# A hand-over between two programs dissolved: attention and the last stages of a perceiver layer in one block

### Which function is being tuned?

```python
def reference(x, ctx, w_q, w_kv, w_out, b_out, ...):   # x (32, 64, 256), ctx (32, 1601, 192), 16 heads of 64
    x = x + xattn(layernorm(x), ctx)     # cross-attention: softmax(q k^T / 8) v, heads joined, @ w_out + b_out
    x = x + mix(layernorm(x))            # token shift, k, v, r = shifted inputs @ Wk, Wv, Wr; a decaying recurrence
                                         # over the 64 tokens; (sigmoid(r) * wkv) @ Wo + bo
    x = x + relu(layernorm(x) @ w1 + b1) @ w2 + b2      # width 1024
    return x
```

### Which lines change?

Both stages become one block, without a barrier. Buffers are placed by hand at fixed addresses, so that those of the last stages lie over those of the attention that are free by then; `x`'s buffer serves the attention as well, and the last stages' PSUM tiles are named views of the attention's. New waits guard each reuse. During the last batch the value weights, the output weights and head pairs 0 and 1 are loaded and split. The last four products stand between the first `v` and `y`. Mixing weights are split in three parts instead of one, after head pairs 8, 9 and 10, and `x`'s first chunks are loaded earlier.

```diff
@@ SyncE
+            def load_values():
+                sp.wait_ge(ct_b_done, 2 * NB)
+                sp.dma_start(wva_raw, w_kv[0:P, INNER:2 * INNER].rearrange("c (j r d) -> c j r d", r=2, d=DH)).then_inc(wv_in, 16)
+                for r in range(2):
...
+            def load(n):
+                c, j = divmod(n, HP)
+                if n == 0:
+                    sp.wait_ge(wv_lo_done, 3)
+                elif n == 1:
+                    sp.wait_ge(o_lo_done, 1)
+                elif n < 4:
+                    sp.wait_ge(moved[0], NB // SPB * (SPP // 4) * MOVES)
+                else:
+                    sp.wait_ge(o_lo_done, n - 2)
...
             def body(r, first, last):
...
                         move(n * PPB - 1, 1, False)
+                    if ends:
+                        load_values()
...
                     move(n * PPB, 0, begins)
+                    if ends:
+                        load(0)
+                        sp.wait_ge(nat_done, 2 * NB)
+                        sp.dma_start(wo_raw, w_out.rearrange("(j p) n -> p j n", p=P)).then_inc(wo_in, 16)
...
             passes(sp, body)
+            for n in range(1, 5):
+                load(n)
             move(NB * PPB - 1, 1, False)
             store(NB - 1, 0)
+            load(5)
+            sp.wait_ge(wo_lo_done, 1)
+            load_x(0)
+            load_x(1)
+            for n in range(6, 9):
+                load(n)
             store(NB - 1, 1)
...
+            load(9)
+            for half in stored:
+                sp.wait_ge(half, 16 * G * NB)
             for m in range(4):
                 sp.dma_start(square[:, m, :, :], squares[m, :, :].rearrange("(k p) n -> p k n", p=P)).then_inc(sq_in, 16)
@@ ScalarE, before each step of the last batch (u = 0 to 7), and after it
+                    if ends and u == 1:
+                        value_weights()
+                    if ends and u == 4:
+                        o_hi(0)
+                    if ends and u == 5:
+                        out_weights()
+                    if ends and u == 7:
+                        o_hi(1)
+                    step(r, j, first)
...
-            value_weights(); hi(0); hi(1); out_weights(); decays(); hi(2); at(0); at(1); hi(3); hi(4); at(2); hi(5); mix_weights()
+            last_share(0); last_high(0); at(0); last_share(1); at(1); o_hi(2); last_high(1); o_hi(3); at(2); last_share(2); last_high(2); at(3)
+            o_hi(4); last_share(3); o_hi(5); last_high(3); at(4); o_hi(6); last_share(4); at(5); o_hi(7); decays(); at(6); o_hi(8); mix_weights(KEY)
+            at(7); o_hi(9); at(8); mix_weights(RECEPTANCE); o_hi(10); at(9); mix_weights(VALUE); out_mix_weights(); o_hi(11); at(10)
@@ VectorE, after the steps of the last batch, and after it
+                    if last and j == SB:
+                        value_weights()
+                    if last and j == SB + 2:
+                        value_weights_lo()
+                    if last and j == SB + 5:
+                        o_lo(0)
+                    if last and j == SB + 7:
+                        o_lo(1)
...
+            last_out(0); at(0); out_weights_lo(); at(1); o_lo(2); last_out(1); at(2); o_lo(3); last_out(2); at(3); o_lo(4); o_lo(5); last_out(3); at(4)
+            o_lo(6); at(5); last_out(4); mix_shares(); o_lo(7); at(6); o_lo(8); at(7); mix_weights_lo(KEY); o_lo(9); at(8); mix_weights_lo(RECEPTANCE)
@@ TensorE, after the last batch
-            v(0); v(1); v(2); y(0); y(1); v(3); v(4); y(2); v(5); y(3); v(6); y(4); v(7); y(5); v(8); y(6); y(7); v(9); y(8)
+            v(0); v(1); last_product(0); y(0); v(2); last_product(1); y(1); v(3); y(2); last_product(2); v(4); y(3); v(5); last_product(3)
+            v(6); y(4); v(7); y(5); v(8); y(6); y(7); v(9); y(8)
```

More of the change, by code:

```diff
@@ L14 @@
+import math
 import numpy as np
@@ L403, in attend_batches @@
     MOVES = 16 * G * G
+    NC, CT = 4, TOK // 4
+    CB, CTT = CT // NQ, CT // P
+    HP = NH // 2
+    KB = DM // P
+    WIDTH = w1.shape[1]
+    FB = WIDTH // P
+    W = 2 * NQ
+    RAW, HIDS = 3, 3
+    PADQ = NQ + 1
+    LN, REC = 2 * CTT + 5, 7
+    KEY, VALUE, RECEPTANCE = 0, 1, 2
+    TURNS = [(0, 0), (0, 1), (0, 2), (1, 0), (0, 3), (1, 1), (1, 2), (1, 3)]
+    shared = resid[:, :, :].rearrange("p t d -> p (t d)")
     with ExitStack() as ctx:
-        sb = lambda name, shape, dt=F32: ctx.enter_context(nc.sbuf_tensor("p2_" + name, shape, dt))
@@ new lines, in attend_and_finish @@
+        hid_hi, hid_lo = ([split[1][:, (2 * n + i) * CT:(2 * n + i + 1) * CT] for n in range(HIDS)] for i in range(2))
+        hid = [raw0[:, n * CT:(n + 1) * CT] for n in range(HIDS)]
+        wva_raw = raw0[:, 0:INNER].rearrange("p (j r d) -> p j r d", r=2, d=DH)
+        wvb_raw = raw0[:, INNER:INNER + HP * DH].rearrange("p (j d) -> p j d", d=DH)
+        low_half, high_half = resid[:, 0:TT // 2, :].rearrange("p t d -> p (t d)"), resid[:, TT // 2:TT, :].rearrange("p t d -> p (t d)")
+        wo_raw = low_half.rearrange("p (j n) -> p j n", n=DM)
@@ L426, in attend_batches @@
+        square = high_half.rearrange("p (m k n) -> p m k n", k=KB, n=DM)
+        w1_raw, w2_raw = high_half.rearrange("p (k n) -> p k n", n=WIDTH), high_half.rearrange("p (f n) -> p f n", n=DM)
         scores = pb("scores", [P, 2048])
         acc = [pb(f"acc{i}", [P, 512]) for i in range(2)]
+        cols = [pb(f"cols{i}", [P, CT]) for i in range(2)]
+        sums = [scores[:, i * 512:(i + 1) * 512] for i in range(2)]
+        mixes = {KEY: scores[:, 1024:1536], RECEPTANCE: scores[:, 1536:2048], VALUE: acc[0][:, :]}
@@ L549, in _ @@
             passes(sp, body)
+            for n in range(1, 5):
+                load(n)
             move(NB * PPB - 1, 1, False)
             store(NB - 1, 0)
-            store(NB - 1, 1)
-            for s in stored:
-                sp.wait_ge(s, 16 * G * NB)
+            load(5)
[4 more added lines that the diff above has]
+                load(n)
+            store(NB - 1, 1)
+            sp.dma_start(channel[:, :, :], channels).then_inc(ch_in, 16)
+            sp.dma_start(b1_col[:, :], b1_cols).then_inc(ch_in, 16)
+            for n, v in enumerate((b_out, bo, b2)):
+                sp.dma_start(bias[:, n, :], v.partition_broadcast(P)).then_inc(b_in, 16)
+            load(9)
+            for half in stored:
+                sp.wait_ge(half, 16 * G * NB)
+            for m in range(4):
+                sp.dma_start(square[:, m, :, :], squares[m, :, :].rearrange("(k p) n -> p k n", p=P)).then_inc(sq_in, 16)
+            for n in range(10, 17):
+                load(n)
+            sp.wait_ge(sq_lo_done, 13)
+            sp.dma_start(w1_raw, w1.rearrange("(k p) n -> p k n", p=P)).then_inc(w1_in, 16)
+            for n in range(17, 27):
+                load(n)
+            sp.wait_ge(w1_lo_done, 1)
+            sp.dma_start(w2_raw, w2.rearrange("(f p) n -> p f n", p=P)).then_inc(w2_in, 16)
+            load(27)
+            sp.wait_ge(w2_lo_done, 1)
+            load_x(2)
+            load(28)
+            load_x(3)
+            for n in range(29, NC * HP):
+                load(n)
+            out_v = out.rearrange("(t b) q d -> (b q) t d", b=P // NQ)
+            for c in range(NC):
+                for half in range(2):
+                    sp.wait_ge(z_added, 2 * c + half + 1)
+                    tiles = slice(c * CTT + 2 * half, c * CTT + 2 * half + 2)
+                    sp.dma_start(out_v[:, tiles, :], resid[:, tiles, :]).then_inc(out_stored, 16)
+            sp.wait_ge(out_stored, 2 * NC * 16)
         @block.gpsimd
@@ L613, in _, with add_bias, to_x, to_mixed @@
                 low(STEPS + j - LAG, j % 4)
+            pool.wait_ge(o_done, STEPS)
+            identity(nc, pool, ident, ident_done)
+            nc.gpsimd.memset(bits(xnT_hi[:, :, :, 0:1]), 0.0).then_inc(pads_zero, 1)
+            nc.gpsimd.memset(bits(xnT_lo[:, :, :, 0:1]), 0.0).then_inc(pads_zero, 1)
+            for o in range(KB):
+                nc.gpsimd.memset(ek[o][:, :, 0:1], 0.0).then_inc(pads_zero, 1)
+                nc.gpsimd.memset(ekv[o][:, :, 0:1], 0.0).then_inc(pads_zero, 1)
+            def add_bias(c, which, done):
+                tiles = resid[:, c * CTT:(c + 1) * CTT, :]
+                row = bias[:, which:which + 1, :].broadcast_to([P, CTT, DM])
+                nc.gpsimd.tensor_tensor(tiles, tiles, row, ALU.add).then_inc(done, 1)
+            def to_x(c):
+                pool.wait_ge(x_in[c], 16)
+                if c == 0:
+                    pool.wait_ge(b_in, 3 * 16)
+                add_bias(c, 0, x_biased)
+            def to_mixed(c):
+                pool.wait_ge(xn_done, (turn_of(0, c) + 1) * CTT)
+                add_bias(c, 1, mixed_biased)
+            def to_fed(c):
+                pool.wait_ge(xn_done, (turn_of(1, c) + 1) * CTT)
+                add_bias(c, 2, fed_biased)
+            to_x(0); to_x(1)
+            nc.gpsimd.memset(decay[:, :, :, :], 1.0).then_inc(decay_done, 1)
+            pool.wait_ge(decay_done, 1)
```

(129 more changed lines are left out.)

526 lines of the change are left out of this document (203 added, 323 removed).

### What did one profiled run look like?

One profiled execution on the slowest core, in us unless ns is written; L12 is line 12 of the kernel. 1 busy time (PEld: TensorE's weight loads), 2 busy tenths in 40 slices (PEclk: granted clock), 3 DMA queues, 4 the chain that ended last, 5 costly groups with the idle time before them and its releaser, 6 DMA issues. The chain is left out here.

```text
span 2431.5 us, 44077 instructions
## 1 busy us (share of the span) xinstructions
PE 2304.4 (95%) x13696; PEld 2106.3 (87%) x13696; DVE 1834.9 (75%) x3672; ACT 1547.7 (64%) x2690; POOL 1601.7 (66%) x796
## 2 busy tenths in 40 slices
PE   4968999999999999999999999999999999589999
PEld 3647999999999999999999999999999998478888
DVE  7766777777777777777777777777777776379884
ACT  4655666666666667667667666666666765355444
POOL 1005888888888888888888888888888875211111
PEclk9979999999999999999999999999999999799999
DMA  5866877888888888888888888888888875686000
GB/s 156 245 181 161 198 193 195 199 202 203 199 199 198 198 199 200 199 203 200 200 198 200 199 199 198 198 198 196 203 200 197 199 183 130 161 203 175 16 9 27
DMA packets 384511, 438.94 MB, mean 181 GB/s; under 512 B 81600, under 2 KB 355392, under 8 KB 384448
## 3 DMA queue, kind: packets, MB, share of 16 engines
q1 hardware_dynamic: 384448, 438.14, 73.4%
HBM read 167.42 MB, written 52.43 MB: 90 GB/s over the span
## 5 line engine op out<-in xcount | busy, mean ns | idle before, releaser
L569 POOL TENSOR_TENSOR p_pt_lo<-p_landed,p_pt_hi 128x768 fp32r<-128x768 f32 (+1 forms) x512 | 1006.9, 1989 | 337.8 <-ACT p_pt_hi L639 337.8
L832 PE MATMUL p_acc<-p_nat,p_pt_hi 128*128 128x384 f32 x3072 | 906.6, 361 | 17.5 <-POOL p_pt_lo L569 12.5
L834 PE MATMUL p_acc<-p_nat,p_pt_lo 128*128 128x192 f32 x3072 | 777.5, 253 | 0.0
L816 PE MATMUL p_scores<-p_ct_hi,p_q_hi 128*128 128x512 f32 (+2 forms) x2048 | 705.9, 348 | 28.9 <-DVE p_ct_hi L789 18.4
L675 ACT ACTIVATE p_prob<-p_scores,p_negmax 128x800 f32<-128x800 f32 (+1 forms) x512 | 471.8, 928 | 396.6 <-DVE p_negmax L754 396.1
L816 PE MATMUL p_scores<-p_ct_hi,p_q_lo 128*128 128x512 f32 (+2 forms) x2048 | 703.5, 347 | 0.0
L832 PEld LDWEIGHTS p_acc<-p_nat,p_pt_hi 128*128 128x128 f32 x3072 | 579.8, 189 | 27.8 <-POOL p_pt_lo L569 12.1
L834 PEld LDWEIGHTS p_acc<-p_nat,p_pt_lo 128*128 128x128 f32 x3072 | 589.0, 192 | 0.0
L639 ACT ACTIVATE p_pt_hi<-p_landed 128x768 fp32r<-128x768 f32 x512 | 405.0, 839 | 180.4 <-PE p_acc L836 141.8
L816 PEld LDWEIGHTS p_scores<-p_ct_hi,p_q_hi 128*128 128x128 f32 x2048 | 391.4, 191 | 77.4 <-issue 18.9
L762 DVE STREAM_TRANSPOSE turned<-p_prob 128x1536 f32<-128x1536 f32 x256 | 452.8, 1769 | 0.0
(11 more groups left out here) (194 smaller groups left out, 3057.7 us busy)
## 6 DMA issues: line engine op xcount, KB each, us to landing
p_landed<-turned SPq DMA_DIRECT2D x2048, 104.0 KB, 2.2
shared<-in_ctx SPq DMA_DIRECT2D x128, 288.0 KB, 4.9
o_scratch<-shared SPq DMA_DIRECT2D x256, 96.0 KB, 2.7
qk_scratch<-p_out_a SPq DMA_DIRECT2D x16, 1024.0 KB, 5.7
p_raw<-o_scratch SPq DMA_DIRECT2D x32, 512.0 KB, 4.4
p_stage<-qk_scratch SPq DMA_DIRECT2D x31, 512.0 KB, 3.9
p_stage<-qk_scratch SPq DMA_DIRECT2D x62, 256.0 KB, 4.3
p_stage<-in_ctxT SPq DMA_DIRECT2D x31, 401.0 KB, 4.6
```

What stands on the lines that cost most here:

```text
L569: nc.gpsimd.tensor_tensor(pt_lo[:, t0:t1, :, :], by_tile(slot, t0, t1), bits(pt_hi[:, t0:t1, :, :]), ALU.subtract).then_inc(pt_lo_done, 1)
L816: last = nc.tensor.matmul(scores[:, S0 + lo:S0 + hi], w, x, start=m == 0, stop=m == len(terms) - 1)
L832: nc.tensor.matmul(acc[k % 2][:, 0:2 * DC], pt_hi[:, t, :, :].rearrange("p i x -> p (i x)"), x[:, t, :], start=t == 0, stop=False, skip_gr ...
L834: nc.tensor.matmul(acc[k % 2][:, 0:DC], pt_lo[:, t, :, :].rearrange("p i x -> p (i x)"), x[:, t, 0:DC], start=False, stop=False, skip_grou ...
```

### How long did it take before?

| | |
|---|---|
| time, median of 3 runs | 2428.96 us (2428.94 to 2431.0) |
| profiled execution | 2433.28 us |
| its span in the trace | 2431.5 us |
| TensorE matmul busy | 2304.4 us (95%) |
| VectorE, ScalarE, GpSimd busy | 1834.9, 1547.7, 1601.7 us |
| busy of TensorE by tenths of time, 2050 to 2130 us | 7.03, 7.03, 5.44, 5.46, 0.00, 3.93, 5.90, 8.96 of 10 us each |
| load of one head pair (`p_raw<-o_scratch`) | 4.4 us from issue to landing |

### What was predicted before the run?

The prediction took TensorE to bound the kernel almost everywhere except at the hand-over from attention to the last stages, where the change acts. Its terms, 39 - 16 - 3 - 4 = 16 us less, gave 2413 us, range 2398 to 2424.

### Did it help?

New time over old: 0.9954, so close to no change.

The changed kernel takes 2417.8 us (median of 7 runs, 2416.72 to 2423.59), the kernel before 2428.96 us (7 runs, 2427.3 to 2436.44): a ratio of 0.9954, with a 95% interval of 0.9939 to 0.997. That is 11.2 us less. The profiled execution took 2417.59 us.

The account below looks back on a forecast made before the run.

Parts of the forecast that it names:

- What is removed behind the last product: From the last product's end to the projection's first addition: about 28 us where 67.4 stood, 39 us less.
- The wait for the mixing squares: Behind the last product: the squares may be loaded only after the last store, a wait of about 11 us.
- The waits on loads in the last batch: Value weights and head pair 1, loaded behind groups of 16 moves, each hold a step back some 8 us, 16 together.
- VectorE's added work: In the last batch: VectorE's additional work may cost 3 us more.
- The drain: The last group of moves, queued behind three head loads, was to cost about 4 us.
- The other side: Every blocking load wait (value weights, pairs 0 and 1, squares) twice as long, using up the 39 us: 2435 us; slower 0.05.

### Why was the prediction right, and where its terms were off?

The forecast was 2413 us (2398 to 2424) and faster; measured were 2417.8 us, 11.2 us less than before where 16 us were forecast. The trade that it described, a shorter stretch behind the last product against a longer last batch and drain, is what happened. Of its terms the loads in the batch were put nearly twice too high, VectorE's work far too low, and the reason given for the longer drain was not the one that the trace shows. The misses partly cancelled, so the total came out nearer than its parts, and that is luck.

The main cause of the outcome is a trade. Once the two stages are one block, the barrier, the loads of the weights and the first six head pairs no longer stand between the last product and the first addition of the projection: that stretch falls from 67.4 to 30.3 us, 37.1 us less. But the changed kernel does part of that work in the last batch, where the kernel before keeps TensorE busy for 51.33 of 51.38 us. From the first to the last of its eight steps' exponentials (steps 8 to 15 in the loop) it takes 72.0 us, 20.6 more, and the drain of the four products 41.6 for 35.8. So 37.1 - 20.6 - 5.7 = 10.8 us, with 277.3 for 277.1 us behind it 10.6, are left. The price in the batch is shown by two runs that differ only in where that work and its loads stand. Both take the last products in a row, with no work for TensorE between them. With the splits left in the batch the kernel took 2430.4 us, no less than the kernel before on its chip (2429.7); with the same splits made by ScalarE and VectorE during the last products instead, it took 2411.0 us, 18.7 us below the kernel before. Between the two the batch fell from 70.6 to 51.3 us, while the drain grew by 0.8 and the stretch behind it by 3.4 us. What the work between the products is worth by itself is not shown as cleanly: the kernel with the splits in the batch and the products in a row also loaded five head pairs later, behind the squares, and its ScalarE waited 8.0 us for two of them.

Step by step:

- **What is removed behind the last product** was forecast at 39 us and measured at 37.1. The wait for the mixing squares, which may be loaded only after the last store, was forecast at 11 us and is 10.28:

```profile
2115.59 3.14 SPq L740 DMA_DIRECT2D resid<-in_squares  x4
...
2126.35 0.91 ACT L962 ACTIVATE p_now_hi<-resid,p_channel 128x256 fp32r<-128x256 f32 x2 [10.28 <-issue]
```

  Loaded early, they made the stretch 6.4 us shorter and the kernel 2413.2 us.

- **The waits on loads in the last batch** were forecast at twice 8 us and cost 4.9 + 3.8 = 8.7 us. The first wait is there: ScalarE waits 8.00 us for the value weights behind 16 moves that take SyncE 10.3 us to issue (forecast 11.1), and step 9 is 7.8 us late. But the load alone is not worth that: issued ahead of the moves, it brought step 9 forward by only 4.9 us, as VectorE's six memsets (3.5 us) then end last. The second, for head pair 1, lasts 5.57 us and makes step 15 late by 3.8 us and not 8, since step 14 was already late for VectorE.

- **VectorE's added work** was forecast at 3 us and is the term that failed most: its memsets keep step 9 late by 2.9 us with the load out of the way, step 11 is 4.4 us late and step 14 is 3.6 us late, 10.9 us together; VectorE idles only 0.7 + 0.8 us in such a step. Its split of head pair 0 was also dearer than elsewhere, 4.5 us and not 1.9, because GpSimd works at the same time (below).

- **TensorE's scores** were in no term: steps 10 and 12 are 0.9 and 0.5 us late, and in both VectorE's second maximum comes that much later because it waits for scores (1.17 and 1.20 us, 0.7 in a step on time). The granted clock was 0.67 and 0.78 there and 1.00 in a step on time, each time after a step in which TensorE had idled, 5.3 and 1.8 us. By windows, steps 10, 12 and, on time, 13:

```profile
2009.69:2017.88 8.19, 7.12 (x31) 6.35 (x31) 4.62 (x10) 5.24 (x9) 5.45 (x3) 0.67 0.22 50
2029.57:2037.37 7.80, 6.73 (x31) 5.91 (x31) 5.67 (x13) 5.50 (x10) 3.89 (x2) 0.78 0.94 255
2037.37:2044.64 7.27, 7.27 (x47) 6.84 (x46) 5.66 (x13) 5.96 (x9) 3.89 (x2) 1.00 0.64 144
```

- **The drain** was forecast 4 us longer, because the last moves stand behind three head pair loads; it is 5.7 us longer, but not for that. The last moves do come late, issued from 2076.82 us on behind a load that waits for VectorE's low part of head pair 1. No engine waits for them: the third product's split begins when the product before it releases it. What is long is the start, where VectorE makes that low part after the last step and TensorE stands still for 8.5 us, to 2075.10, and then takes 4.21 us, at a granted clock of 0.50, for the 9 matmuls of `v(1)`; another such product later, at 1.00, takes 2.07. From there to the last product it is never idle. From the timelines of VectorE, SyncE and ScalarE, and the second line from the chain that ended last:

```profile
2072.48 2.56 DVE L1201 TENSOR_TENSOR p_split<-p_raw,p_split 128x512 fp32r<-128x512 f32 x1
2075.10 4.21 PE p_cols L1436 x9
...
2076.82 10.29 SPq L633 DMA_DIRECT2D p_landed<-turned  x16
...
2090.51 1.58 ACT L883 ACTIVATE p_pt_hi<-p_landed 128x768 fp32r<-128x768 f32 x2 [2.79 <-PE p_acc L1409]
```

  That the size was nearly right is chance.

- **The other side**, every blocking wait twice as long, did not come; the squares took what was forecast, pair 1 less. The 2435 us that the prediction gave for it also don't follow from its own terms: 16 - 8 - 8 - 11 = -11 us would be 2440.

Together: 16 forecast, - 1.9 behind the last product, + 7.3 for the loads, - 7.9 for VectorE, - 1.4 for the scores, - 1.7 in the drain, makes 10.4 us; the ledger's 10.6 differ by rounding, by 0.2 us at the end and by the 0.4 us by which step 9 was late in the kernel before as well.

The terms of the batch do not simply add, and the runs show it. With VectorE's two low parts given to GpSimd, steps 11 and 14 were on time, and the kernel took 2416.8 us all the same, since step 12 took 10.3 us behind GpSimd's new work and step 15 waited 9.26 us for head pair 1. With the load of pair 1 ahead of the moves the last exponential came 5.0 us sooner after that of step 8 and the kernel took 2416.4 us, for ScalarE then waited 7.2 us for moves in the drain. The load of the value weights gave its time back (2412.1 us): it went into a gap of the queue, and the moves behind it began at 1991.30 as they had at 1991.37.

### What carries over to other kernels?

Work brought forward over a barrier should go where the engines that do it idle. In a steady stage that keeps one engine full, two other engines that look 59 and 77% busy can have little slack for it when each step passes through both: here the batch took 19.3 us more for work that, done during the last products, made the drain 0.8 us and the stretch behind it 3.4 us longer. An in-order list that blocks on a load inherits everything ahead of that load in the issuing queue, so a load that a busy engine waits for goes ahead of a long group of transfers if its space is free; but look at what the group itself releases. Add up such a change by stretches between marks that both traces share; each stretch then tells a price, and the sum must meet the measured time. Then look in each stretch for the wait that the forecast named, as a size that fits doesn't show its cause.

### What did the runs show of the hardware that was not expected?

VectorE's and GpSimd's subtractions slow each other. VectorE's low part of a head pair, with and without GpSimd at work beside it, in the changed kernel (groups by shape, the mean in ns is the last number ahead of the idle time), in the step after exponential 13:

```profile
L1201 DVE TENSOR_TENSOR p_split<-p_raw,p_split 128x512 fp32r<-128x512 f32 x1 | 2.6, 2600 | 0.0
L1200 DVE TENSOR_TENSOR p_split<-p_raw,p_split 128x1024 fp32r<-128x1024 f32 x1 | 1.9, 1927 | 0.0
```

in the drain:

```profile
L1200 DVE TENSOR_TENSOR p_split<-p_raw,p_split 128x1024 fp32r<-128x1024 f32 x5 | 6.2, 1234 | 3.9 <-ACT p_split L981 3.9
L1201 DVE TENSOR_TENSOR p_split<-p_raw,p_split 128x512 fp32r<-128x512 f32 x5 | 3.4, 683 | 0.0
```

and GpSimd's two, beside the first:

```profile
L777 POOL TENSOR_TENSOR p_pt_lo<-p_landed,p_pt_hi 128x896 fp32r<-128x896 f32 x1 | 3.1, 3097 | 0.0
L777 POOL TENSOR_TENSOR p_pt_lo<-p_landed,p_pt_hi 128x768 fp32r<-128x768 f32 x1 | 1.9, 1852 | 3.3 <-ACT p_pt_hi L883 3.3
```

The pair costs VectorE 4.5 us in place of 1.9, and GpSimd's 128x896, 2.12 us elsewhere, takes 3.10. The ends alternate: GpSimd's first ends at 2048.03 + 1.85 = 2049.88 and VectorE's first, begun at 2049.03, at 2050.96; GpSimd's second ends at about 2052.9 and VectorE's second at 2053.5 us. Each ends 1.1, 2.0 and 0.5 us after the other's end, near the 1.23, 2.12 and 0.68 us that it takes by itself. The Trainium skill's "SBUF — State Buffer" says that a VectorE instruction with two inputs in SBUF contends with a GpSimd one that reads SBUF (section "Who interferes with whom"), and that the second one to issue blocks until the first finishes (section "Summary: rules for kernel authors"); the trace agrees, 2600 ns against 683.

SyncE needs 0.64 us for each move of 104 KB in a group of 16 that takes 10.3 us, more than twice the 4.6 us that a head pair takes to land. The Trainium skill's "DMA: Bandwidth & Descriptors" (section "Issuing engines are not separate DMA queues") calls the sequencer's time for initiating a DMA usually small relative to the DMA; here it is 0.64 us of issue for a move that lands 2.3 us after it, over a quarter, and 16 of them in a row held the load of the value weights back by 10.3 us. A second queue for the loads was not tried.

The first exponential of the whole kernel is at 177.86 us in the one trace of before and at 172.9 to 173.5 us in the seven traces with the single block. The work up to there is the same, the buffers' addresses differ; most of the difference lies in TensorE's wait for the first split part of the context, 18.4 us in before and 13.8 us in the changed kernel. Whether that is an effect of the change or the chance of one execution stays open. The medians' 11.2 us less are nearly all in the ledger's 10.6, which speaks for chance, but their interval (7 to 15 us) does not decide it.
